# Attention with 8 features a head: scores in four 32-row strips

## The chip, the cores and the metric

The kernel runs on one core of a Trainium2 chip. A core has a matrix engine (TensorE, PE in the profile) that writes only to PSUM, three engines for elementwise work (VectorE as DVE, ScalarE as ACT, GpSimd as POOL) and a queue engine for transfers (SyncE, SP). Each engine runs its own instructions in order and waits for the others through semaphores. PSUM has eight banks of 512 float32 numbers in each of 128 partitions. The metric is the device time of the whole kernel in microseconds.

## The reference

Eight layers stand one after another, each added to `x` (64 items of 64 tokens with 128 features), each on layer-normed tokens. The change touches the two that have 16 heads of 8 features. In the first of them the queries come from the tokens and the keys and values from a context; in the second (a latent attention) all come from the tokens, half of a head's features are turned by a position angle, and a causal mask holds.

```python
# third cross attention: 16 heads of 8
q = (x @ wq + bq).reshape(B, SQ, 16, 8)
k = (y @ wk + bk).reshape(B, SKV, 16, 8)
v = (y @ wv + bv).reshape(B, SKV, 16, 8)
attn = softmax(einsum('bqhd,bkhd->bhqk', q, k) / sqrt(8))
out = einsum('bhqk,bkhd->bqhd', attn, v).reshape(B, SQ, 128) @ wo + bo
...
# latent attention: 16 heads of 4 plain and 4 turned features
kk = concat([k, k_rope], -1); qq = concat([q, q_rope], -1)
scores = where(causal, einsum('bqhd,bkhd->bhqk', qq, kk) / sqrt(8), min)
y = einsum('bhqk,bkhd->bqhd', softmax(scores), v) @ W_o
```

## The kernel before

Tokens are worked on in 32 tiles of 128 (two items of 64). Both attentions run through one function, `narrow_attention`, called with the tag `l2xa` (no mask) and `mlaa` (causal mask). Queries and keys stand with the 128 features in the partitions, all heads below one another. A head has only 8 of the 128 rows, so the keys of a tile are spread first: `own` (L2284) writes 16 copies of the tile's keys, each multiplied by a 0/1 column that leaves one head's rows, 4 heads by VectorE and 12 by GpSimd. Then one matmul per item and half of the heads (L2302) contracts over all 128 rows: the queries of one item (64 columns, so one column half of the array) are the weights and 8 spread heads (512 columns) stream through. Item 0 uses the left half of the array and item 1 the right half. The scores of a tile fill banks 0 and 1 (`S`), 8 heads in each; every bank has its own signals, so a bank's work can go on when the other isn't done. With a mask, a bfloat16 matmul of the identity and the mask (L2299) goes into each bank first.

VectorE takes each head's maximum (L2397) and subtracts it (L2401), bank by bank; ScalarE takes the exponential (L2359); TensorE turns the probabilities two heads at a time (`turn`, L2311, 8 transposes into banks 2 and 3); ScalarE copies them out (L2378); TensorE weighs the values with them (`weigh`, L2323, 16 matmuls into bank 4 or 5, two extra columns give the sums); VectorE divides (L2408, L2411); TensorE turns the heads (`turn_heads`, L2330) and projects them (`project`, L2335); VectorE adds the rows to `x` and takes their statistics (L2419, L2421).

The order on each engine is written out by hand as a slot that is repeated 32 times (`over_tiles`; four slots before and after a loop of four): TensorE in slot t does turn(t), scores(t+2), turn_heads(t-1), weigh(t), project(t-1). Nothing but the semaphore waits moves it.

Of the kernel before, what the change touches and what calls it, by code (L numbers as in the profile page):

```python
# [11 lines left out]
F32 = mybir.dt.float32  # L12
# [6 lines left out]
P = 128  # L19
D = 128  # L20
# [53 lines left out]
class Core:  # L74


    def __init__(self, nc, ctx, dram):
        self.nc, self.dram = nc, dram

        def sb(name, shape, dt=F32):  # L80
# [20 lines left out]
        self.ps = [ctx.enter_context(nc.psum_tensor(f"bank{2 * i}_{2 * i + 1}", [P, 2, 512], F32))  # L101
                   for i in range(3)]
# [2106 lines left out]
VCOLS = H // 2 * PAIR  # L2209


class Narrow:


    def __init__(self, k, ctx, tag):
# [6 lines left out]
        self.own = sb("own", [P, H])  # L2222
# [4 lines left out]
    def load(self, sp, k, own):  # L2227
        sp.dma_start(self.own[:, :], k.dram[own]).then_inc(self.masks_in, 16)
        sp.dma_start(self.parity[:, :], k.dram["const_parity"]).then_inc(self.masks_in, 16)
# [16 lines left out]

def narrow_attention(k, tag, nw, wo, mask, load_next):
# [3 lines left out]
    own_dve = 4  # L2251
    with ExitStack() as ctx:
# [15 lines left out]
        S, T, O = k.ps  # L2268
        queries_ready, values_ready = sem("queries_ready"), sem("values_ready")
        own0_ready, own1_ready = sem("own0_ready"), sem("own1_ready")  # L2270
# [7 lines left out]

        def own(eng, u, s, hs, ready):

            after(eng, scored, 2 * u - 2)
            kt = nw.k[:, bass.ds(u * P, P)].rearrange("p (a n) -> p a n", a=1).to_broadcast(
                [P, hs.stop - hs.start, P])
            eng.tensor_tensor(keys[s % 2][:, hs, :], kt, spread(nw.own[:, hs], P), ALU.mult).then_inc(ready, 1)  # L2284

# [5 lines left out]
        def _(pe):  # L2291
            def scores(u, s):
                pe.wait_ge(queries_ready, u + 1)
                pe.wait_ge(own0_ready, u + 1)
                pe.wait_ge(own1_ready, u + 1)
                for j in range(2):
                    after(pe, shifted, 2 * u - 1 + j)
                    if mask is not None:
                        pe.matmul(S[:, j, :], k.identb[:, :], mask, start=True, stop=True)  # L2299
                    for b in range(2):  # L2300
                        rows = slice(b * SEQ, (b + 1) * SEQ)
                        last = pe.matmul(S[rows, j, :], queries[s % 2][:, rows],  # L2302
                                         keys[s % 2][:, 8 * j:8 * j + 8, rows], start=mask is None,
                                         stop=True, skip_group_check=mask is not None)
                    last.then_inc(scored, 1)

            def turn(t, s):
                pe.wait_ge(exp_ready, t + 1)
                after(pe, probT_ready, t)
                for p in range(H // 2):  # L2310
                    last = pe.transpose(T[:, p // 4, (p % 4) * P:(p % 4 + 1) * P],  # L2311
                                        prob[s % 2][:, 2 * p:2 * p + 2, :].rearrange("p h k -> p (h k)"),
                                        k.ident[:, :])
                last.then_inc(turned, 1)

            def weigh(t, s):
                pe.wait_ge(probT_ready, t + 1)
                pe.wait_ge(values_ready, t + 1)
                after(pe, heads_ready, t - 1)
                for p in range(H // 2):  # L2320
                    for b in range(2):
                        rows = slice(b * SEQ, (b + 1) * SEQ)
                        last = pe.matmul(O[rows, s % 2, p * PAIR:(p + 1) * PAIR], probT[:, p, rows],  # L2323
# [3 lines left out]
            def turn_heads(t, s):  # L2327
                pe.wait_ge(heads_ready, t + 1)
                after(pe, headsT_ready, t)
                pe.transpose(k.r7[:, 0:P], heads[s % 2][:, :], k.ident[:, :]).then_inc(heads_turned, 1)  # L2330

            def project(t):
                pe.wait_ge(headsT_ready, t + 1)
                after(pe, updated, t)
                pe.matmul(k.r6[:, 0:D], headsT[:, :], wo, start=True, stop=True).then_inc(projected, 1)  # L2335
# [15 lines left out]
            over_tiles(pe, slot)  # L2351
            turn_heads(TILES - 1, 3)
# [3 lines left out]
        def _(act):  # L2356
            def exp(u, s):
                act.wait_ge(shifted, 2 * u + 2)
# [3 lines left out]
            def copy_values(u, s):  # L2362
                after(act, weighed, u - 1)
                act.copy(values[s % 2][:, :, :], nw.v[:, bass.ds(u * 2, 2), :]).then_inc(values_ready, 1)

            for u in range(AHEAD):
                copy_values(u, u)
            exp(0, 0)

            def copy_headsT(t):  # L2370
                act.wait_ge(heads_turned, t + 1)
                after(act, projected, t)
                act.copy(headsT[:, :], k.r7[:, 0:P]).then_inc(headsT_ready, 1)
# [12 lines left out]

            over_tiles(act, slot)
            copy_headsT(TILES - 1)

        @block.vector  # L2390
        def _(dve):
            def softmax(u, s):
                scores = [S[:, j, :].rearrange("p (h k) -> p h k", k=SEQ) for j in range(2)]
# [644 lines left out]
```

## Time and profile before

| | us |
|---|---|
| median of 3 runs (2152.10 to 2156.82) | 2156.44 |
| span of the profiled execution | 2154.3 |
| TensorE busy | 1808.5 (84%) |
| VectorE busy | 1336.1 (62%) |
| ScalarE busy | 759.2 (35%) |
| GpSimd busy | 548.4 (25%) |
| 8-feature attention without mask, from 885.5 to 1044.5 | 159.0 |
| the one with mask, from 1128.3 to 1310.6 | 182.3 |

The profiled execution's own time is its span, from the first to the last instruction; the median of the timed runs is 2.1 us above it. The busy shares are means over stages of different kinds. The two stages of the change are 341 us together, 16% of the span. In a stage of 32 equal tiles the number to look for is the pitch, from one tile's instruction to the same one of the next tile.

### The profile page before, as it was taken

To read this page: it belongs to the slowest core of one execution; us is meant where nothing else is said; L and a number is where in the kernel's file an instruction comes from. 1 tells how busy PE (TensorE), PEld (TensorE's weight loads), DVE (VectorE), ACT (ScalarE), POOL (GpSimd) and SP (SyncE) were. 2 spreads that over 40 slices of the span, in tenths; PEclk is the share of its full clock that TensorE was granted. 3 is DMA by queue.
4 is the path that set the end of the run, shared out by engine and by line. 5 is a ranking of instruction groups with operands and counts; after the bars stand their busy time and mean duration, and the time that the engine had idled before them with its cause. 6 is when DMAs were issued, how large, how long until landed. Compare 5 with 4: busy or idle time off the path is not lost. (4 is left out here: it accounts for less than half of the span.)

```text
span 2154.3 us, 44217 instructions
## 1 busy us (share of the span) xinstructions
PE 1808.5 (84%) x16191; PEld 1195.4 (55%) x16192; DVE 1336.1 (62%) x2840; ACT 759.2 (35%) x1190; POOL 548.4 (25%) x567
## 2 busy tenths in 40 slices
PE   5999999979367587899499996999799999992495
PEld 4566666643235375466254554888466666651264
DVE  4555565543777835699766885777556565553255
ACT  2333333332464542256213554222233333331121
POOL 1112212100013122466146550000212112123443
PEclk9999999999559687899798998999799999996798
DMA  7000000000000000100001000000200000005113
GB/s 184 2 2 0 0 0 0 1 20 0 11 1 1 6 0 1 33 1 0 3 9 29 0 0 1 1 0 0 79 2 1 0 0 0 0 1 113 46 47 108
DMA packets 54129, 37.91 MB, mean 18 GB/s; under 512 B 11570, under 2 KB 50708, under 8 KB 53908
## 3 DMA queue, kind: packets, MB, share of 16 engines
q1 hardware_dynamic: 51732, 31.92, 6.2%
q0 software_dynamic: 2304, 4.74, 0.7%
q8 instruction: 60, 0.98, 0.2%
q14 instruction: 33, 0.27, 0.0%
HBM read 27.17 MB, written 9.47 MB: 17 GB/s over the span
## 5 line engine op out<-in xcount | busy, mean ns | idle before, releaser
L346 POOL TENSOR_TENSOR l0x_prob<-l0x_prob,l0x_share 128x1024 f32<-128x1024 f32 x32 | 60.8, 1901 | 324.7 <-DVE l0x_share L341 324.7
L346 POOL TENSOR_TENSOR l3x_prob<-l3x_prob,l3x_share 128x1024 f32<-128x1024 f32 x32 | 60.8, 1901 | 323.4 <-DVE l3x_share L341 323.4
L909 PE MATMUL bank<-l2f_xnT,odd 128*128 (+1 forms) x512 | 134.8, 387 | 0.6 <-DVEq L2794 0.6
L485 PE MATMUL bank<-l0x_xnT,l0x_m 128*96 128x256 f32 x512 | 125.8, 398 | 2.2 <-ACT l0x_qh L495 2.2
L485 PE MATMUL bank<-l3x_xnT,l3x_m 128*96 128x256 f32 x512 | 125.3, 396 | 2.2 <-ACT l3x_qh L495 2.2
L285 PE MATMUL bank<-l0x_w,l0x_keys 128*64 128x512 f32 x512 | 123.3, 602 | 3.6 <-ACT l0x_values L293 3.6
L285 PE MATMUL bank<-l3x_w,l3x_keys 128*64 128x512 f32 x512 | 122.5, 599 | 3.6 <-ACT l3x_values L293 3.6
L485 PEld LDWEIGHTS bank<-l0x_xnT,l0x_m 128*96 128x96 f32 x512 | 77.3, 165 | 60.9 <-issue 23.8
L485 PEld LDWEIGHTS bank<-l3x_xnT,l3x_m 128*96 128x96 f32 x512 | 77.3, 165 | 60.8 <-issue 23.8
L2284 POOL TENSOR_TENSOR l2xa_keys<-l2x_k_all,l2x_own 128x1536 f32<-128x1536 f32 x32 | 88.5, 2766 | 79.1 <-PE bank L2302 44.5
L2284 POOL TENSOR_TENSOR mlaa_keys<-mla_k_all,mla_own 128x1536 f32<-128x1536 f32 x32 | 88.5, 2766 | 66.6 <-PE bank L2302 66.3
L936 ACT ACTIVATE l2f_silu<-bank 128x256 f32<-128x256 f32 x128 | 49.1, 383 | 129.5 <-PE bank L909 129.5
L909 PEld LDWEIGHTS bank<-l2f_xnT,odd 128*128 128x128 f32 x512 | 89.3, 194 | 8.0 <-DVEq L2794 0.8
L924 PEld LDWEIGHTS bank<-odd,l2f_hidden 128*128 128x128 f32 x512 | 76.4, 194 | 18.5 <-DVE l2f_hidden L955 11.0
L924 PE MATMUL bank<-odd,l2f_hidden 128*128 128x128 f32 x512 | 80.6, 281 | 6.5 <-DVE l2f_hidden L955 6.4
L1587 DVE TENSOR_TENSOR l3f_hidden<-bank,spare 128x512 f32<-128x512 f32 x40 | 27.7, 692 | 91.5 <-PE bank L1501 91.5
L955 DVE TENSOR_TENSOR l2f_hidden<-l2f_silu,bank 128x256 f32<-128x256 f32 x128 | 53.6, 419 | 43.3 <-ACT l2f_silu L936 41.0
L976 DVE SCALAR_TENSOR_TENSOR spare<-bank,l2f_weight,spare 128x128 f32 (+1 forms) x256 | 77.3, 343 | 1.5 <-PE bank L924 1.3
L321 DVE TENSOR_REDUCE l3x_top<-bank 128x16 f32<-128x1024 f32 x32 | 39.2, 1224 | 62.7 <-PE bank L258 62.7
L321 DVE TENSOR_REDUCE l0x_top<-bank 128x16 f32<-128x1024 f32 x32 | 39.2, 1224 | 62.6 <-PE bank L258 62.6
L2302 PE MATMUL bank<-mlaa_keys,mlaa_queries 128*64 128x512 f32 x256 | 73.9, 657 | 0.0
L2302 PE MATMUL bank<-l2xa_keys,l2xa_queries 128*64 128x512 f32 x256 | 66.8, 645 | 8.2 <-POOL l2xa_queries L2446 4.5
(458 smaller groups left out, 4213.7 us busy)
## 6 DMA issues: line engine op xcount, KB each, us to landing
odd<-in_L_ffn_w SPq DMA_DIRECT2D x2, 1408.0 KB, 8.4
expert_rows<-l3f_blank SPq DMA_DIRECT2D x1, 2580.0 KB, 21.7
l3f_rows<-expert_rows SPq DMA_DIRECT2D x40, 64.5 KB, 1.8
odd<-in_L_ffn_W SPq DMA_DIRECT2D x10, 256.0 KB, 5.8
x<-in_x SPq DMA_DIRECT2D x4, 512.0 KB, 7.9
odd<-in_L_ffn_W SPq DMA_DIRECT2D x1, 2048.0 KB, 9.3
spare<-in_L_ffn_b SPq DMA_DIRECT2D x1, 2048.0 KB, 7.2
l3f_blank<-expert_results SPq DMA_DIRECT2D x4, 512.0 KB, 6.1
```

Of the source, the lines that this page charges most:

```text
L285: last = pe.matmul(a.V[par * SEQ:(par + 1) * SEQ, j, :], a.keys[s % 2][:, b * SEQ:(b + 1) * SEQ], w[:, j, :, par, :], start=True, stop=True)
L321: dve.tensor_reduce(a.top[s % 2][:, :], scores, AX.X, ALU.max).then_inc(a.top_ready, 1)
L346: pool.tensor_tensor(a.prob[s % 2][:, :, :], a.prob[s % 2][:, :, :], a.share[s % 2][:, :].rearrange("p (h a) -> p h a", a=1).to_broadcast( ...
L485: last = pe.matmul(bank[0:C, e * GT:(e + 1) * GT], f.m[:, 8 * hh + 2 * j + e, :], a.xnT[g][:, :], start=True, stop=True)
L909: last = pe.matmul(out, self.up[:, e, c * P:(c + 1) * P], moving, start=True, stop=True)
L924: last = pe.matmul(out, self.hidden[par][:, c, j * P:(j + 1) * P], self.down[:, e, c, :], start=c == 0, stop=c == self.chunks - 1)
L936: act.activation(self.silu[par][:, :], banks[:, 0, 0:GT], ACT.Silu).then_inc(self.silu_ready, 1)
L955: dve.tensor_tensor(self.hidden[par][:, 0, :], self.silu[par][:, :], k.ps[par][:, 1, 0:GT], ALU.mult).then_inc(self.hidden_ready, 1)
L976: last = dve.scalar_tensor_tensor(xt, k.ps[2][:, par, j * D:(j + 1) * D], w, xt, ALU.mult, ALU.add)
L1587: dve.tensor_tensor(hidden[s][:, :], k.ps[0][:, s % 2, :], b1[:, bass.ds(e, 1), :].rearrange("p a f -> p (a f)"), ALU.add).then_inc(biased, 1)
L2284: eng.tensor_tensor(keys[s % 2][:, hs, :], kt, spread(nw.own[:, hs], P), ALU.mult).then_inc(ready, 1)
L2302: last = pe.matmul(S[rows, j, :], queries[s % 2][:, rows], keys[s % 2][:, 8 * j:8 * j + 8, rows], start=mask is None, stop=True, skip_grou ...
```

## The change

Four heads now share a strip of 32 rows of the array. Only 4 copies of a tile's keys are written (each has one head of every strip), all by GpSimd. A tile's scores are 8 matmuls of 32 rows, 64 columns of weights and 256 streamed columns, one for each item and strip. Each strip has a bank: the scores take 256 columns in banks 0 to 3, the turned probabilities bank 4 alone, the weighed values bank 5 alone, the turned heads bank 6, the projection bank 7. The two signals of the scores become one, with one maximum and one subtraction over 1024 columns. A tile's turning is cut into two parts of 4 transposes that use the same bank in turn, with two copies by ScalarE; `probT` has two buffers. weigh(t-1) stands in slot t and turn_heads, project and update two slots late. For the latent attention the features are ordered head by head (4 plain, 4 turned), so its weights are copied in strided pieces and the tables of angles repeat every 8 rows.

```diff
-        keys = [sb(f"keys{i}", [D, H, P]) for i in range(2)]
+        keys = [sb(f"keys{i}", [D, IN_STRIP, P]) for i in range(2)]
-        probT = sb("probT", [P, H // 2, P])
+        probT = [sb(f"probT{i}", [P, H // 2, P]) for i in range(2)]
-        S, T, O = k.ps
+        S, T, O = k.banks[:, 0:STRIPS, 0:IN_STRIP * SEQ], k.banks[:, 4, :], k.banks[:, 5, 0:VCOLS]
...
             def scores(u, s):
                 pe.wait_ge(queries_ready, u + 1)
-                pe.wait_ge(own0_ready, u + 1)
-                pe.wait_ge(own1_ready, u + 1)
-                for j in range(2):
-                    after(pe, shifted, 2 * u - 1 + j)
-                    if mask is not None:
-                        pe.matmul(S[:, j, :], k.identb[:, :], mask, start=True, stop=True)
-                    for b in range(2):
-                        rows = slice(b * SEQ, (b + 1) * SEQ)
-                        last = pe.matmul(S[rows, j, :], queries[s % 2][:, rows],
-                                         keys[s % 2][:, 8 * j:8 * j + 8, rows], start=mask is None,
-                                         stop=True, skip_group_check=mask is not None)
-                    last.then_inc(scored, 1)
+                pe.wait_ge(own_ready, u + 1)
+                after(pe, shifted, u)
+                if mask is not None:
+                    for r in range(STRIPS):
+                        pe.matmul(S[:, r, :], k.identb[:, :], mask, start=True, stop=True)
+                for b in range(2):
+                    items = slice(b * SEQ, (b + 1) * SEQ)
+                    for r in range(STRIPS):
+                        strip = slice(r * STRIP, (r + 1) * STRIP)
+                        last = pe.matmul(S[items, r, :], queries[s % 2][strip, items],
+                                         keys[s % 2][strip, :, items], start=mask is None, stop=True,
+                                         skip_group_check=mask is not None)
+                last.then_inc(scored, 1)
...
             def slot(t, s):
-                turn(t, s)
+                turn(t, s, 0)
                 if not is_last(t, AHEAD):
                     scores(t + AHEAD, (s + AHEAD) % 4)
-                before = not (isinstance(t, int) and t == 0)
-                if before:
-                    turn_heads(t - 1, (s + 3) % 4)
-                weigh(t, s)
-                if before:
-                    project(t - 1)
+                if started(t, 2):
+                    turn_heads(t - 2, (s + 2) % 4)
+                turn(t, s, 1)
+                if started(t, 1):
+                    weigh(t - 1, (s + 3) % 4)
+                if started(t, 2):
+                    project(t - 2)
...
             def slot(t, s):
-                act.wait_ge(turned, t + 1)
-                after(act, weighed, t)
-                act.copy(probT[:, :, :], T[:, :, :].rearrange("p a (c q) -> p (a c) q", q=P)).then_inc(
-                    probT_ready, 1)
                 if not is_last(t):
                     exp(t + 1, (s + 1) % 4)
-                if not (isinstance(t, int) and t == 0):
-                    copy_headsT(t - 1)
-                if not is_last(t, AHEAD):
-                    copy_values(t + AHEAD, (s + AHEAD) % 4)
+                copy_probT(t, s, 0)
+                if started(t, 2):
+                    copy_headsT(t - 2)
+                copy_probT(t, s, 1)
+                copy_values(t, s)
...
-                for j in range(2):
-                    dve.wait_ge(scored, 2 * u + 1 + j)
-                    dve.tensor_reduce(top[s % 2][:, heads_of[j]], scores[j], AX.X, ALU.max).then_inc(top_ready, 1)
-                after(dve, turned, u - 1)
-                for j in range(2):
-                    dve.wait_ge(top_ready, 2 * u + 1 + j)
-                    dve.tensor_tensor(prob[s % 2][:, heads_of[j], :], scores[j],
-                                      spread(top[s % 2][:, heads_of[j]], SEQ), ALU.subtract).then_inc(shifted, 1)
+                dve.wait_ge(scored, u + 1)
+                dve.tensor_reduce(by_strip, scores, AX.X, ALU.max).then_inc(top_ready, 1)
+                dve.wait_ge(top_ready, u + 1)
+                after(dve, turned, 2 * u - 2)
+                dve.tensor_tensor(prob[s % 2][:, :, :].rearrange("p (r a) k -> p r a k", r=STRIPS), scores,
+                                  by_strip.rearrange("p r (a o) -> p r a o", o=1).to_broadcast(
+                                      [P, STRIPS, IN_STRIP, SEQ]), ALU.subtract).then_inc(shifted, 1)
...
             def slot(t, s):
-                if not is_last(t, AHEAD + 1):
-                    own(dve, t + AHEAD + 1, (s + AHEAD + 1) % 4, slice(0, own_dve), own0_ready)
                 if not is_last(t, AHEAD):
                     softmax(t + AHEAD, (s + AHEAD) % 4)
-                divide(t, s)
-                if not (isinstance(t, int) and t == 0):
-                    update(t - 1)
+                if started(t, 1):
+                    divide(t - 1, (s + 3) % 4)
+                if started(t, 2):
+                    update(t - 2)
...
             def stage(u, s):
-                own(pool, u, s, slice(own_dve, H), own1_ready)
+                after(pool, scored, u - 1)
+                kt = nw.k[:, bass.ds(u * P, P)].rearrange("p (a n) -> p a n", a=1).to_broadcast(
+                    [P, IN_STRIP, P])
+                pool.tensor_tensor(keys[s % 2][:, :, :], kt, spread(nw.own[:, :], P), ALU.mult).then_inc(
+                    own_ready, 1)
...
-        causal = outer.enter_context(nc.sbuf_tensor("mla_causal", [P, 512], BF16))
+        causal = outer.enter_context(nc.sbuf_tensor("mla_causal", [P, IN_STRIP * SEQ], BF16))
```

On TensorE, in the attention without mask, one slot (t = 2) stood like this before (keys: the spread keys; prob, probT: the probabilities and their turned copy; a name such as bank_3 is a PSUM tensor, by its last bank):

```order
L2311 MATMUL bank_3<-ident,l2xa_prob 128x128 x8
L2302 MATMUL bank_1<-l2xa_keys,l2xa_queries 64x512 x4
L2330 MATMUL bank<-ident,l2xa_heads 128x128
L2323 MATMUL bank_5<-l2xa_values,l2xa_probT 64x18 x16
L2335 MATMUL bank<-even,l2xa_headsT 128x128
```

and one slot (t = 2), with the first part of the next, stands like this now (all of banks 0 to 5 are one tensor, so bank_5 names any of them):

```order
L2314 MATMUL bank_5<-ident,l2xa_prob 128x128 x4
L2304 MATMUL bank_5<-l2xa_keys,l2xa_queries 64x256 x8
L2333 MATMUL bank<-ident,l2xa_heads 128x128
L2314 MATMUL bank_5<-ident,l2xa_prob 128x128 x4
L2326 MATMUL bank_5<-l2xa_values,l2xa_probT 64x18 x16
L2338 MATMUL bank<-even,l2xa_headsT 128x128
L2314 MATMUL bank_5<-ident,l2xa_prob 128x128 x4
```

The second half of the turning stands behind the scores and the turned heads of another tile, and the weighing that follows it is of the tile before.

On VectorE, same stage, one slot (t = 1) before (share: the reciprocal sums; heads: the divided heads):

```order
L2284 TENSOR_TENSOR l2xa_keys0<-l2x_k_all,l2x_own 128x512
L2397 TENSOR_REDUCE l2xa_top1<-bank0_1 128x8 x2
L2401 TENSOR_TENSOR l2xa_prob1<-bank0_1,l2xa_top1 128x512 x2
L2408 RECIPROCAL l2xa_share1<-bank4_5 128x16
L2411 TENSOR_TENSOR l2xa_heads1<-bank4_5,l2xa_share1 128x128
L2419 TENSOR_TENSOR x<-x,bank6 128x128
L2421 BN_STATS stats<-x 128x6
```

and one (t = 3) now:

```order
L2406 TENSOR_REDUCE l2xa_top1<-bank0_5 128x16
L2409 TENSOR_TENSOR l2xa_prob1<-bank0_5,l2xa_top1 128x1024
L2417 RECIPROCAL l2xa_share0<-bank0_5 128x16
L2420 TENSOR_TENSOR l2xa_heads0<-bank0_5,l2xa_share0 128x128
L2428 TENSOR_TENSOR x<-x,bank7 128x128
L2430 BN_STATS stats<-x 128x6
```

The spreading is gone from VectorE, the softmax is two instructions in place of four, and the division belongs to the tile one slot back.

## Rows read from the trace of the kernel before

**Rows 1.** Page, its first line: span.
```profile
span 2154.3 us, 44217 instructions
```
**Rows 2.** Windows: stretch, its length, busy us of each engine, clock, DMA share.
```profile
910.00:1034.00 124.00, 124.00 (x1404) 76.41 (x1402) 113.31 (x251) 74.48 (x112) 79.93 (x54) 1.00 0.00 1
1150.00:1300.00 150.00, 150.00 (x1543) 82.18 (x1541) 120.08 (x259) 77.11 (x116) 84.59 (x56) 1.00 0.00 0
...
400.00:500.00 100.00, 86.91 (x680) 49.52 (x677) 45.12 (x89) 32.05 (x46) 10.56 (x13) 0.97 0.05 11
...
600.00:700.00 100.00, 67.19 (x567) 45.48 (x566) 72.60 (x165) 50.20 (x88) 25.41 (x38) 0.77 0.00 1
```
**Rows 3.** Timeline, no mask: start, length, engine, line, operation, count, idle before.
```profile
955.86 1.94 PE L2302 MATMUL bank<-l2xa_keys,l2xa_queries 128*64 128x512 f32 x8
...
957.72 0.33 PE L2330 MATMUL bank<-ident,l2xa_heads 128*128 128x128 f32 x1
...
957.98 1.11 PE L2323 MATMUL bank<-l2xa_values,l2xa_probT 128*64 128x18 f32 x32
...
959.03 0.49 PE L2335 MATMUL bank<-even,l2xa_headsT 128*128 128x128 f32 x2
...
959.35 1.04 PE L2311 MATMUL bank<-ident,l2xa_prob 128*128 128x128 f32 x8
...
960.32 1.94 PE L2302 MATMUL bank<-l2xa_keys,l2xa_queries 128*64 128x512 f32 x8
...
964.11 0.25 DVE L2408 RECIPROCAL l2xa_share<-bank 128x16 f32<-128x16 f32 x1
...
965.24 0.73 DVE L2284 TENSOR_TENSOR l2xa_keys<-l2x_k_all,l2x_own 128x512 f32<-128x512 f32 x1
```
**Rows 4.** L2302 within 955.9 to 956.0, then within 954 to 960.
```profile
L2302 PE MATMUL bank<-l2xa_keys,l2xa_queries x2: 643/643/643, 955.9 to 955.9; 128*64 128x512 f32 x2
...
L2302 PE MATMUL bank<-l2xa_keys,l2xa_queries x8: 592/592/643, 955.9 to 957.2; 128*64 128x512 f32 x8
```
**Rows 5.** Timeline, the attention with mask: masks and scores of two tiles.
```profile
1219.70 0.38 PE L2299 MATMUL bank<-mla_causal,identb 128*128 128x512 bf16 x1
...
1220.01 1.08 PE L2302 MATMUL bank<-mlaa_keys,mlaa_queries 128*64 128x512 f32 x4
...
1225.16 1.08 PE L2302 MATMUL bank<-mlaa_keys,mlaa_queries 128*64 128x512 f32 x4
```
**Rows 6.** Timeline, stage before the masked attention: float32 matmuls over the whole array.
```profile
1083.86 1.02 PE L2683 MATMUL bank<-mla_xnT,mla_full 128*128 128x512 f32 x2
...
1084.72 1.02 PE L2685 MATMUL bank<-mla_xnT,mla_full 128*128 128x512 f32 x2
```
**Rows 7.** Timeline, first layer's attention: its softmax over 1024 columns.
```profile
303.86 2.08 PE L258 MATMUL bank<-l0x_keys,l0x_qh 96*64 96x64 f32 x64
...
305.78 1.89 PE L285 MATMUL bank<-l0x_w,l0x_keys 128*64 128x512 f32 x8
305.99 1.22 DVE L321 TENSOR_REDUCE l0x_top<-bank 128x16 f32<-128x1024 f32 x1 [2.42 <-PE bank L258]
307.25 1.22 DVE L324 TENSOR_TENSOR l0x_prob<-bank,l0x_top 128x1024 f32<-128x1024 f32 x1
```
**Rows 8.** Groups by line, ScalarE: a copy of 512 columns out of PSUM.
```profile
L724 ACT COPY l2x_xnT<-bank 128x512 f32<-128x512 f32 x8 | 4.7, 585 | 13.1 <-PE bank L716 13.1
```
**Rows 9.** Timeline, end of the attention without mask: ScalarE's chain.
```profile
1036.28 1.01 ACT L2378 COPY l2xa_probT<-bank 128x1024 f32<-128x1024 f32 x1 [0.85 <-PE bank L2311]
1037.19 1.06 ACT L2359 ACTIVATE l2xa_prob<-l2xa_prob 128x1024 f32<-128x1024 f32 x1
...
1037.35 1.11 PE L2323 MATMUL bank<-l2xa_values,l2xa_probT 128*64 128x18 f32 x32 [0.89 <-ACT l2xa_probT L2378]
```
**Rows 10.** Timeline, start of the attention without mask, and GpSimd in mid-stage.
```profile
889.00 3.68 PE L2302 MATMUL bank<-l2xa_keys,l2xa_queries 128*64 128x512 f32 x8 [4.52 <-POOL l2xa_queries L2446]
...
957.98 2.75 POOL L2284 TENSOR_TENSOR l2xa_keys<-l2x_k_all,l2x_own 128x1536 f32<-128x1536 f32 x1 [1.48 <-PE bank L2302]
```

More of the change, by code:

```diff
@@ L100, in __init__ @@
         self.odd = sb("odd", [P, self.odd_words])
-        self.ps = [ctx.enter_context(nc.psum_tensor(f"bank{2 * i}_{2 * i + 1}", [P, 2, 512], F32))
-                   for i in range(3)]
+        self.banks = ctx.enter_context(nc.psum_tensor("bank0_5", [P, 6, 512], F32))
+        self.ps = [self.banks[:, 2 * i:2 * i + 2, :] for i in range(3)]
         self.r6 = ctx.enter_context(nc.psum_tensor("bank6", [P, 512], F32))
@@ L2209 @@
 VCOLS = H // 2 * PAIR
+STRIP, STRIPS = 32, 4
+IN_STRIP = H // STRIPS
 class Narrow:
@@ L2221, in __init__ @@
         self.v = sb("v_all", [P, BATCH, VCOLS])
-        self.own = sb("own", [P, H])
+        self.own = sb("own", [P, IN_STRIP])
         self.parity = sb("parity", [P, 16])
@@ L2244, in values_vector, with started @@
         return dve.tensor_tensor(v, bank.rearrange("p (c n) -> p c n", n=16), mask, ALU.mult)
+def started(t, n):
+    return not (isinstance(t, int) and t < n)
 def narrow_attention(k, tag, nw, wo, mask, load_next):
@@ L2277, in narrow_attention @@
         AHEAD = 2
[L2279 to L2284, printed above, removed]
         @block.sync
@@ L2316, in weigh @@
             def weigh(t, s):
-                pe.wait_ge(probT_ready, t + 1)
+                pe.wait_ge(probT_ready, 2 * t + 2)
                 pe.wait_ge(values_ready, t + 1)
-                after(pe, heads_ready, t - 1)
+                after(pe, heads_ready, t)
                 for p in range(H // 2):
@@ L2322, in weigh @@
                         rows = slice(b * SEQ, (b + 1) * SEQ)
-                        last = pe.matmul(O[rows, s % 2, p * PAIR:(p + 1) * PAIR], probT[:, p, rows],
+                        last = pe.matmul(O[rows, p * PAIR:(p + 1) * PAIR], probT[s % 2][:, p, rows],
                                          values[s % 2][:, b, p * PAIR:(p + 1) * PAIR], start=True, stop=True)
@@ L2334, in project @@
                 after(pe, updated, t)
-                pe.matmul(k.r6[:, 0:D], headsT[:, :], wo, start=True, stop=True).then_inc(projected, 1)
+                pe.matmul(update_rows, headsT[:, :], wo, start=True, stop=True).then_inc(projected, 1)
             for u in range(AHEAD):
@@ L2357, in exp, with copy_probT, copy_values @@
             def exp(u, s):
-                act.wait_ge(shifted, 2 * u + 2)
+                act.wait_ge(shifted, u + 1)
                 act.activation(prob[s % 2][:, :, :], prob[s % 2][:, :, :], ACT.Exp, scale=scale).then_inc(
                     exp_ready, 1)
[L2362 to L2368, printed above, removed]
+            def copy_probT(t, s, part):
+                act.wait_ge(turned, 2 * t + part + 1)
+                if part == 0:
+                    after(act, weighed, t - 1)
+                act.copy(probT[s % 2][:, 4 * part:4 * part + 4, :], T.rearrange("p (c q) -> p c q", q=P)).then_inc(
+                    probT_ready, 1)
+            def copy_values(t, s):
+                after(act, weighed, t - 1)
+                act.copy(values[s % 2][:, :, :], nw.v[:, bass.ds(t * 2, 2), :]).then_inc(values_ready, 1)
             def copy_headsT(t):
@@ L2890, in shape_constants @@
     feature = np.arange(P)
-    head = np.arange(H)
-    own8 = (feature[:, None] // (D // H) == head).astype(np.float32)
-    own4 = ((feature[:, None] % 64) // HH == head).astype(np.float32)
+    own = ((feature[:, None] // 8) % IN_STRIP == np.arange(IN_STRIP)).astype(np.float32)
     position = np.arange(SEQ, dtype=np.float32)
@@ L2897, in shape_constants @@
     cos, sin = np.ones((P, SEQ), np.float32), np.zeros((P, SEQ), np.float32)
-    cos[64:], sin[64:] = np.tile(np.cos(angle), (H, 1)), np.tile(np.sin(angle), (H, 1))
+    rotary = feature % 8 >= HH
+    cos[rotary], sin[rotary] = np.tile(np.cos(angle), (H, 1)), np.tile(np.sin(angle), (H, 1))
     query = feature[:, None] % SEQ
```

64 lines of the change are left out of this document (36 added, 28 removed).

## The prediction

> **What bounds the kernel now.** I read the page's span first [rows 1], then the busy time by stretch [rows 2], then the timeline of single tiles in the two changed stages [rows 3, 5]. In the middle of both stages TensorE is busy in all of the stretch, 124.00 of 124.00 us and 150.00 of 150.00 us, at the full 2.4 GHz; VectorE has 113.31 of 124.00 (91%) in the first and 120.08 of 150.00 (80%) in the second [rows 2]. A busy TensorE can hide waits, so I checked the timeline: scores at 955.86, turned heads at 957.72, weighing at 957.98, projection at 959.03, turning at 959.35, scores again at 960.32, and none of these rows names an idle time before it [rows 3]. So the pitch without mask is 4.46 us and all of it is TensorE: scores 1.86, turned heads 0.26, weighing 1.05, projection 0.32, turning 0.97. With mask the pitch is 1225.16 - 1220.01 = 5.15 us [rows 5].
>
> **What two overlapping matmuls look like.** A float32 matmul over the whole array with 512 columns takes 1084.72 - 1083.86 = 0.86 us and leaves two records, 0.43 us each [rows 6]; 256 columns are then 0.21 a record. The four score matmuls of a tile leave eight records, which at 0.43 would be 3.44 us, and they take 1.86: two records start together at 955.9, the last at 957.2 [rows 4]. So the left and the right column half already work at once: four steps of 0.43 = 1.72, and 0.14 until the next instruction.
>
> **The change, part by part.**
>
> *Scores.* Eight matmuls, sixteen records of 0.21 us. Strips that work side by side aren't shown by any row, so I bound S, the time from the first score to TensorE's next instruction. Below: all eight at once, 0.43 + 0.14 = 0.57. Above: one at a time, 16 x 0.21 + 0.14 = 3.55. Between them stands the feeding of weights: the weighing puts 32 loads and matmuls through in 1.05 us, 0.033 each [rows 3]; sixteen take 0.5, and the last pair's second record would end about 0.9 to 1.1 after the first start. Four at once (two strips by two halves) give the same: 2 x 0.43 + 0.14 = 1.0. I take 0.9, since the halves overlap fully in rows 4 and the loads are the nearest limit.
>
> The Trainium skill ("TensorE: Matmul & The Clock Gate", Part 3, The mechanism) says that different tiles of the array run at once about 4 ns apart, which by the estimate 0.57 + 7 x 0.004 would make S 0.60 and the sum below -66 us. The same section says that matmuls start and end strictly in program order; the halves of rows 4 start together although the first one's second record stands between them, so the trace speaks for a looser order. By the strict rule the second record of each strip would hold up the next strip; that is the second rival below.
>
> *One score buffer and one signal.* Before, bank 0 could be refilled while bank 1 was being subtracted. Now the next scores wait for the whole subtraction, and the maximum waits for all scores. I write down each ring and take the longest as the new pitch.
>
> - Ring 1, VectorE alone: maximum to subtraction 1.26, subtraction 1.22 [rows 7], then reciprocal, division, update and statistics 965.24 - 964.11 = 1.13 [rows 3]. Sum 3.61. The spreading on VectorE (0.73 a tile) and two of four softmax starts are gone.
> - Ring 2, scores and softmax: subtraction ends, TensorE starts 0.06 later (as the weighing does 0.06 after the copy's end at 1037.29 [rows 9]), S, then 0.21 from TensorE's next start to the maximum (305.78 to 305.99 [rows 7]), then 1.26 + 1.22. Sum S + 2.75 = 3.65.
> - Ring 3, over two tiles: subtraction, 0.03, exponential 1.06 less 0.10 (the engine starts its next that much before the end: copy 1.01 long, next 0.91 later [rows 9]), half copy 0.585 [rows 8], 0.06, half turning 0.49, weighing 1.05, projection 0.32, half turning 0.48, the next but one scores S, 0.21, softmax 2.48. Sum 6.67 + S = 7.57 for two tiles, 3.79 for one. This is the price of the single turning bank: the second half waits for the copy of the first.
> - Ring 4, TensorE alone: S + 2.60 = 3.50.
>
> So the pitch without mask becomes 3.79: (4.46 - 3.79) x 32 = **-21.4 us**. TensorE stops being the bound; the chain exponential, copy, turning is late next, just ahead of rings 1 and 2.
>
> *With mask.* Four masks of 256 columns in place of two of 512: the same columns. One mask of 512 took 1220.01 - 1219.70 = 0.31 to the scores [rows 5], 0.21 for its columns and 0.10 around them; now all 1024 columns stand together ahead of the scores, 0.43 + 0.10 = 0.53. That is added to S: ring 2 is 4.18, ring 3 4.05, ring 4 4.03. Pitch 4.18: (5.15 - 4.18) x 32 = **-31.0 us**.
>
> *GpSimd and ScalarE* stay hidden. GpSimd writes 4 heads instead of 12; even at the old 2.75 [rows 10] it would fit into the pitch. ScalarE is busy 74.48 of 124.00 us [rows 2], 2.7 us a tile; the copy cut in two adds 2 x 0.585 - 1.01 = 0.16, so it has 2.9 us to do in 3.8. If this cover were gone the pitch would still be no more than those 2.9 us.
>
> *Ends.* The first scores waited 4.52 us for GpSimd [rows 10]; with a third of the heads they start up to 1.9 us earlier in each stage. One more slot at the end adds up to 2 us. I count 0, within 4 us for both stages together. The strided weight copies and the angle tables keep their element counts: 0.
>
> **Sum.** 2154.3 - 21.4 - 31.0 = 2101.9 for the span; the median before lies 2.1 above the span, so **2104 us**. With S = 0.57 it is -26.9 - 40.5 = -67, 2089; with S = 1.1, -18.4 - 24.6 = -43, 2113; with the ends, 2085 to 2117 is the forecast's own range.
>
> **Rivals.**
> 1. *Strips overlap in part*, S 1.1 to 1.7 (a queue for each column half, in which a strip's second record holds up the next strip, gives 5 x 0.21 + 0.14 = 1.2). At 1.4 ring 2 gives 4.15 and 4.68: -25 us, 2131. For it: no row shows strips at once. Against: the halves pass each other in rows 4.
> 2. *Strips don't gain time, and the single buffer costs* (slower). Place: scores on TensorE; price: ring 2 at S + 2.75. If only the halves overlap, S = 1.86 as before, the pitches are 4.61 and 5.14, +4.5 us, 2161; with strict order, S = 9 x 0.21 + 0.14 = 2.06, +17 us, 2174. It decides from S = 1.79 on, where both stages together gain nothing. If nothing overlaps, S = 3.55: 6.30 and 6.83, +113 us, 2269. For it: the softmax is exposed behind the scores. Against: a part of the array already works beside another.
> 3. *The clock falls* because TensorE waits in each tile: at half clock ring 4 alone would be 7.0 and 8.1, some +175 us. A stretch with TensorE busy for 67 of 100 us shows 0.77 of the clock, one with 87 of 100 shows 0.97 [rows 2]; here 3.50 of 3.79 us stay busy, so I give it little.
>
> **How the numbers follow.** Forecast 0.66; rival 1 0.13; rival 2 with halves or strict order 0.11, with nothing overlapping 0.05; rival 3 0.02; the rest, mishaps in waits that no row shows, 0.03. Two in ten may lie outside: the range goes from 2083 to 2142, the forecast's own and most of rival 1. About 0.2%, 4.3 us, is what a measurement here can tell from no change: faster is the forecast and rival 1, 0.79; within 0.2% is the mild end of rival 2, 0.05; slower the rest, 0.16.
>
> **What would show it.** Right: sixteen score records a tile, several with one start, turned heads 0.6 to 1.1 us after the first score; pitches near 3.8 and 4.2; TensorE with a wait for ScalarE's copy ahead of the second half turning without mask, and for VectorE's subtraction with mask. Wrong: score records that start one behind another at 0.21, a maximum that begins over 1.7 us after the first score, or a granted clock below 0.95 in these stages.

## The result and the profile after

The change takes 2096.47 us (median of 4 runs, 2095.11 to 2098.75) against 2154.27 before (2151.99 to 2156.82): ratio 0.9737, 95% interval 0.9723 to 0.9751, faster by 58 us (57 by the ratio). The forecast was 2104, the range 2083 to 2142.

The page of the changed kernel, its span:

```profile
span 2095.7 us, 45213 instructions
```

The span is 58.6 us shorter than that of [rows 1]. From the first spreading of keys to the last statistics the stage without mask took 135.0 us (159.0 before) and the masked one 143.4 (182.3 before): together -62.9, and +4.3 elsewhere. Its windows in mid-stage, columns as in [rows 2]:

```profile
905.00:1005.00 100.00, 91.32 (x1554) 65.77 (x1553) 88.35 (x157) 68.83 (x132) 33.08 (x52) 0.99 0.00 1
1140.00:1230.00 90.00, 89.25 (x1396) 62.73 (x1395) 75.87 (x135) 59.96 (x111) 28.00 (x44) 1.00 0.00 0
```

TensorE is no longer busy all of the time without mask (91 of 100 us), and its granted clock stayed at 0.99 and 1.00 there. In the first tiles of that stage it was low in both kernels: 0.53 from 890 to 900 us and 0.50 from 900 to 905 here, 0.58 and 0.68 in the kernel before. When it rises differs from run to run: from 905 to 915 us it was 0.87 here and 0.63 in change_again below, whose stage took 2.2 us longer.

Next the score line alone, as in [rows 4]: what lies within 954.62 to 954.7, then within 954.55 to 955.2.

```profile
L2304 PE MATMUL bank<-l2xa_keys,l2xa_queries x8: 424/425/426, 954.6 to 954.6; 32*64 32x256 f32 x8
...
L2304 PE MATMUL bank<-l2xa_keys,l2xa_queries x16: 373/400/426, 954.6 to 954.9; 32*64 32x256 f32 x16
```

Eight records of 0.42 us stand side by side, the first record of each of the eight matmuls; before, two did. All sixteen have started by 954.9. The timeline of one tile without mask, against [rows 3]:

```profile
951.67 1.23 DVE L2406 TENSOR_REDUCE l2xa_top<-bank 128x16 f32<-128x1024 f32 x1
953.04 1.22 DVE L2409 TENSOR_TENSOR l2xa_prob<-bank,l2xa_top 128x1024 f32<-128x1024 f32 x1
...
954.29 1.06 ACT L2366 ACTIVATE l2xa_prob<-l2xa_prob 128x1024 f32<-128x1024 f32 x1 [0.57 <-DVE l2xa_prob L2409]
...
954.60 0.23 PEld L2304 LDWEIGHTS bank<-l2xa_keys,l2xa_queries 32*64 32x64 f32 x16 [0.17 <-issue]
954.60 0.69 PE L2304 MATMUL bank<-l2xa_keys,l2xa_queries 32*64 32x256 f32 x16
...
955.09 0.29 DVE L2430 BATCH_NORM_STATS2 stats<-x  x1
...
955.22 0.33 PE L2333 MATMUL bank<-ident,l2xa_heads 128*128 128x128 f32 x1
955.26 0.57 ACT L2373 COPY l2xa_probT<-bank 128x512 f32<-128x512 f32 x1
955.40 1.23 DVE L2406 TENSOR_REDUCE l2xa_top<-bank 128x16 f32<-128x1024 f32 x1
...
955.88 0.66 PE L2314 MATMUL bank<-ident,l2xa_prob 128*128 128x128 f32 x4 [0.33 <-ACT l2xa_probT L2373]
...
956.46 1.11 PE L2326 MATMUL bank<-l2xa_values,l2xa_probT 128*64 128x18 f32 x32
...
957.83 0.60 PE L2314 MATMUL bank<-ident,l2xa_prob 128*128 128x128 f32 x4
...
958.36 0.69 PE L2304 MATMUL bank<-l2xa_keys,l2xa_queries 32*64 32x256 f32 x16
...
959.29 1.23 DVE L2406 TENSOR_REDUCE l2xa_top<-bank 128x16 f32<-128x1024 f32 x1 [0.19 <-PE bank L2304]
...
1004.47 1.23 DVE L2406 TENSOR_REDUCE l2xa_top<-bank 128x16 f32<-128x1024 f32 x1
1005.73 1.23 DVE L2409 TENSOR_TENSOR l2xa_prob<-bank,l2xa_top 128x1024 f32<-128x1024 f32 x1
```

S, from the first score to the turned heads, is 0.62 us where scores took 1.86. From maximum to maximum it is 955.40 - 951.67 = 3.73 in this tile and 959.29 - 955.40 = 3.89 in the next. The wait of 0.19 us in front of 959.29 comes back in every fourth tile, the first of each pass through the loop of four slots; four tiles in mid-stage take 15.1 us, so the mean pitch is 3.78.

Two rings are nearly equal here. One is the prediction's ring 3: the exponential starts 0.03 us after the subtraction's end, the copy follows it, TensorE waits 0.33 us for the copy ahead of the second half turning, and from there to the scores at 958.36 no row of TensorE names a wait. The maximum at 955.40 then starts 0.11 after the end drawn for the scores (955.29), as it does with mask, where it waits for them. The other is VectorE's own work, whose last row ends at 955.38. It ends before the maximum starts; where VectorE has no time to spare, in keys_on_vector below, each maximum starts 0.08 before that end. So in such tiles the chain over the copy brings the scores last, and VectorE is about 0.1 us behind it. Only in the tile after each late one does VectorE alone set the start.

The last two rows are for later: there the step from maximum to subtraction is 1.26, at 951.67 it is 1.37. With mask, against [rows 5]:

```profile
1181.27 0.61 PE L2299 MATMUL bank<-mla_causal,identb 128*128 128x256 bf16 x4
1181.81 0.69 PE L2304 MATMUL bank<-mlaa_keys,mlaa_queries 32*64 32x256 f32 x16
1182.42 0.33 PE L2333 MATMUL bank<-ident,mlaa_heads 128*128 128x128 f32 x1
1182.60 1.23 DVE L2406 TENSOR_REDUCE mlaa_top<-bank 128x16 f32<-128x1024 f32 x1 [0.27 <-PE bank L2304]
...
1183.97 1.22 DVE L2409 TENSOR_TENSOR mlaa_prob<-bank,mlaa_top 128x1024 f32<-128x1024 f32 x1
...
1184.78 0.60 PE L2314 MATMUL bank<-ident,mlaa_prob 128*128 128x128 f32 x4
...
1185.34 0.60 PE L2299 MATMUL bank<-mla_causal,identb 128*128 128x256 bf16 x4
...
1185.87 0.69 PE L2304 MATMUL bank<-mlaa_keys,mlaa_queries 32*64 32x256 f32 x16
```

The pitch is 4.06 in three tiles of four and 3.98 in the fourth, 4.04 in the mean. VectorE now waits 0.23 to 0.35 us in each tile for the scores. The subtraction ends at 1185.19 and the masks of the next tile start 0.15 later; TensorE shows no idle time there because the half turning before them is drawn 0.60 long, though early_masks below starts its masks 0.43 after the same row. A small wait can hide in a matmul's modelled end.

The start of the stage, against [rows 10]: the spreading takes 1.04 us, and TensorE's first wait fell from 4.52 to 2.35 us.

```profile
887.14 1.04 POOL L2455 TENSOR_TENSOR l2xa_keys<-l2x_k_all,l2x_own 128x512 f32<-128x512 f32 x1 [35.44 <-POOLq L2495]
...
888.47 0.69 PE L2304 MATMUL bank<-l2xa_keys,l2xa_queries 32*64 32x256 f32 x16 [2.35 <-POOL l2xa_queries L2457]
```

### The profile page after: what moved, and what is told of

It reads as the page before. It is cut to its first block and busy times, and to the rows that moved or that the text cites. A ratio compares the mean times of both kernels' runs of the same rounds, so it can differ in the third digit from the quotient of the medians.

```text
span 2095.7 us, 45213 instructions
## 1 busy us (share of the span) xinstructions
PE 1740.3 (83%) x16767; PEld 1192.2 (57%) x16768; DVE 1282.2 (61%) x2648; ACT 759.5 (36%) x1254; POOL 433.6 (21%) x567
## 5 line engine op out<-in xcount | busy, mean ns | idle before, releaser
L495 DVE COPY l0x_qh<-bank 96x512 f32<-96x512 f32 x64 | 43.5, 680 | 45.0 <-PE bank L485 45.0
L495 DVE COPY l3x_qh<-bank 96x512 f32<-96x512 f32 x64 | 43.5, 680 | 45.0 <-PE bank L485 45.0
L305 PEld LDWEIGHTS bank<-l0x_values,l0x_probT 128*64 128x64 f32 x1024 | 58.2, 137 | 18.9 <-issue 18.9
L305 PEld LDWEIGHTS bank<-l3x_values,l3x_probT 128*64 128x64 f32 x1024 | 58.1, 137 | 18.9 <-issue 18.9
```

The costliest lines, as they stand in the source:

```text
L305: last = pe.matmul(a.k.r6[rows, 0:D], a.probT[:, p, rows], a.values[s % 2][:, b, p, :], start=p == 0, stop=p == H // 2 - 1)
L495: copy(a.qh[g][:, h:h + 2, :], (a.k.r6, a.k.r7)[j % 2][0:C, :].rearrange("c (e q) -> c e q", e=2)).then_inc(ready, 1)
```

## The experiments

Theory: strips that work side by side shrink S, and with it every ring that the scores stand in. Rivals: the gain is GpSimd's shorter spreading, or the later weighing, and not the strips. All edits are made to the changed kernel; the kernel before took 2155.57, 2155.78 and 2156.78 us in the first three sessions and 2155.8 in the last.

**one_strip: all eight score matmuls in one strip of rows.**

```diff
-                        strip = slice(r * STRIP, (r + 1) * STRIP)
+                        strip = slice(0, STRIP)
```

> All eight score matmuls of a tile read rows 0 to 31, so strips can't overlap and only the column halves can (the scores are then those of strip 0 alone). Theory (overlapping strips are what pays, and the softmax is exposed behind the scores): the scores take 1.86 us a tile instead of 0.62; pitch without mask S + 2.92 = 4.78, with mask 5.31, so +74 us on 2096, about 2170, slower than before. Rival (the gain comes from the new order and from taking the spreading off VectorE): at most +10 us, under 2106.

Measured: 2502.98 us (2501.8 to 2505.56), ratio 1.1612 (1.1583 to 1.1642). Its window in the stage without mask:

```profile
910.00:1200.00 290.00, 290.00 (x1708) 193.02 (x1707) 102.82 (x171) 82.54 (x145) 34.39 (x54) 0.50 0.00 0
```

The timeline of its scores in that stretch:

```profile
1000.22 5.44 PE L2304 MATMUL bank<-l2xa_keys,l2xa_queries 32*64 32x256 f32 x16
1005.59 0.47 PE L2333 MATMUL bank<-ident,l2xa_heads 128*128 128x128 f32 x1
```

The direction holds, the size doesn't: the granted clock was 0.50 in the whole stage, though TensorE was busy 290.00 of 290.00 us. At that clock a record takes 0.427; S = 5.37 is 12.6 of them, not the 16 of no overlap and not 8 of two halves side by side (whole_rows_by_item below, in the same order, has 2.76 us at 0.21 a record, about 13). The run mixes two effects, so it can't price the strips.

**two_strips.**

```diff
-                        strip = slice(r * STRIP, (r + 1) * STRIP)
+                        strip = slice(r % 2 * STRIP, (r % 2 + 1) * STRIP)
```

> Strips 0 and 1 are used twice each (scores of strips 2 and 3 are replaced by those of 0 and 1), so four matmuls can run at once. Theory: scores 1.0 us a tile, pitches 3.92 and 4.45, +19 us, about 2115; the unmasked stage moves less (+6) since VectorE bounds it there, the masked one more (+13). Rival (VectorE covers the scores in both): 2096, no change.

Measured: 2216.58 us (2210.51 to 2228.82), ratio 1.0276 (1.0246 to 1.0306). Its windows, without mask and late in the masked stage:

```profile
900.00:1000.00 100.00, 100.00 (x897) 72.29 (x899) 53.29 (x89) 43.68 (x76) 19.08 (x30) 0.50 0.00 1
1290.00:1360.00 70.00, 66.63 (x1000) 49.02 (x1003) 53.86 (x96) 42.94 (x80) 20.03 (x32) 1.00 0.00 0
```

TensorE's timeline where the clock was full:

```profile
1332.71 1.10 PE L2304 MATMUL bank<-mlaa_keys,mlaa_queries 32*64 32x256 f32 x16
1333.74 0.33 PE L2333 MATMUL bank<-ident,mlaa_heads 128*128 128x128 f32 x1
...
1337.16 0.46 PE L2304 MATMUL bank<-mlaa_keys,mlaa_queries 32*64 32x256 f32 x4
```

At full clock S is 1.03 and the masked pitch 4.45, as expected; the total was missed because the clock stood at 0.50 in the stage without mask and in part of the other.

**whole_rows_by_item and whole_rows_paired: no strips, all 128 rows in every score matmul.** The operands keep the packed layout; the second also lets the two items of a strip follow each other, as the two column halves did before.

```diff
-                        strip = slice(r * STRIP, (r + 1) * STRIP)
+                        strip = slice(0, P)
```
```diff
-                for b in range(2):
-                    items = slice(b * SEQ, (b + 1) * SEQ)
-                    for r in range(STRIPS):
-                        strip = slice(r * STRIP, (r + 1) * STRIP)
+                for r in range(STRIPS):
+                    for b in range(2):
+                        items = slice(b * SEQ, (b + 1) * SEQ)
+                        strip = slice(0, P)
```

> As whole_rows_paired, with the change's order: for each item all four banks. Theory (a record that waits for its array half is passed only by records that stand close behind it): the halves overlap only near the middle of the sixteen records, 12 to 13 steps of 0.21 us, scores about 2.8 us a tile, pitches 5.7 and 6.25, about 2235. Rival (any record may pass): as whole_rows_paired, 2170.

> Every score matmul contracts over all 128 rows instead of its strip, for each bank both items in turn; bank layout, columns and order of the rest as in the change (a score is then the sum over four heads). No strips, only the column halves side by side. Theory (the strips are what pays): scores 1.86 us a tile at full clock, pitches 4.78 and 5.31, 2170, slower than before. Theory 2 (what slowed one_strip was the clock, which follows how many rows work): the clock stays at 1.00 here. Rival (the order and the relief of VectorE are the gain): under 2110.

Measured by item: 2222.45 us (2218.65 to 2229.94), ratio 1.0312 (1.0282 to 1.0343); paired: 2168.7 (2162.83 to 2175.83), ratio 1.0056 (1.0032 to 1.0079). TensorE's timeline by item:

```profile
953.32 2.83 PE L2304 MATMUL bank<-l2xa_keys,l2xa_queries 128*64 128x256 f32 x16 [0.18 <-DVE l2xa_prob L2409]
956.08 0.33 PE L2333 MATMUL bank<-ident,l2xa_heads 128*128 128x128 f32 x1
```

The paired kernel's timeline, with VectorE's maximum:

```profile
950.05 1.95 PE L2304 MATMUL bank<-l2xa_keys,l2xa_queries 128*64 128x256 f32 x16 [0.17 <-DVE l2xa_prob L2409]
951.93 0.33 PE L2333 MATMUL bank<-ident,l2xa_heads 128*128 128x128 f32 x1
952.04 1.22 DVE L2406 TENSOR_REDUCE l2xa_top<-bank 128x16 f32<-128x1024 f32 x1 [1.01 <-PE bank L2304]
...
954.68 0.44 PE L2304 MATMUL bank<-l2xa_keys,l2xa_queries 128*64 128x256 f32 x2
```

The clock was 1.00 from 905 to 1040 us in both. S is 2.76 and 1.88. The pitch of the tiles shown is 4.63 in the paired kernel, where the loop starts again, and 4.72 in the others; the mean without mask is 5.59 by item and 4.70 paired, where ring 2 (S + 2.75) gives 5.51 and 4.63. VectorE waits 1.01 us for the scores in the paired kernel. With mask the paired mean is 5.24. Before, it was 4.46 and 5.15. This settles the main question: with everything else of the change in place, GpSimd's shorter spreading and the later weighing with it, and no strips, the kernel is slower than before, by 0.6% even in the better order. By the ratios the strips are worth (1.0312 - 0.9737) x 2155 = 124 us in the order of the change, and (1.0056 - 0.9741) x 2155 = 68 us in pairs (paired_strips, next).

**paired_strips: the strips kept, only that order.**

```diff
-                for b in range(2):
-                    items = slice(b * SEQ, (b + 1) * SEQ)
-                    for r in range(STRIPS):
+                for r in range(STRIPS):
+                    for b in range(2):
+                        items = slice(b * SEQ, (b + 1) * SEQ)
```

> The eight score matmuls in another order: for each strip both items, instead of for each item all strips. Theory (all eight run at once, the order doesn't matter): scores 0.62 us a tile, 2096 within 5 us. Rival (only a few records ahead can pass a held one, so that order decides): scores 0.7 to 1.0 us, with mask +0.1 to +0.4 a tile, 2100 to 2115.

Measured: 2096.89 us (2095.38 to 2102.44), ratio 0.9741 (0.9725 to 0.9757). With strips the order makes no difference; without them it is worth 54 us.

**keys_on_vector: the spreading of keys moved to VectorE.** The line that moves:

```diff
-                pool.tensor_tensor(keys[s % 2][:, :, :], kt, spread(nw.own[:, :], P), ALU.mult).then_inc(
+                dve.tensor_tensor(keys[s % 2][:, :, :], kt, spread(nw.own[:, :], P), ALU.mult).then_inc(
```

> The four copies of the keys are spread by VectorE instead of GpSimd, one instruction of about 0.73 us a tile. Theory (VectorE has no free time without mask, 0.33 us a tile with mask): pitch without mask 3.73 + 0.73 = 4.46, with mask 4.46, so +23 and +13 us, about 2132. Rival (the ring of exponential, copy and turning bounds the unmasked stage, as the prediction had it, and VectorE has room): +10 us or less in all.

Measured: 2122.73 us (2121.55 to 2128.99), ratio 0.9848 (0.9823 to 0.9873). VectorE's timeline:

```profile
953.74 0.77 DVE L2437 TENSOR_TENSOR l2xa_keys<-l2x_k_all,l2x_own 128x512 f32<-128x512 f32 x1
954.43 1.21 DVE L2406 TENSOR_REDUCE l2xa_top<-bank 128x16 f32<-128x1024 f32 x1
```

The maximum starts 954.43 - 953.74 = 0.69 us after the spreading does and 0.08 before the end drawn for it. These 0.69 us lengthen the mean pitch without mask from 3.78 to 4.36 and with mask from 4.04 to 4.32, where 4.46 was expected for both; by the ratios the kernel takes (0.9848 - 0.9737) x 2155 = 24 us more, where the theory had 36. So VectorE alone needs about 4.36 - 0.69 = 3.67 a tile without mask: it had 0.1 us of room in the change, not more. The rival, that it had plenty, falls; but the run doesn't make VectorE the bound of the change, since a ring just ahead of it would show the same.

**weigh_same_slot: weighing, turned heads, projection, division and update back one tile, the rest of the change kept.** ScalarE's copies move with them. From TensorE's part:

```diff
-                if started(t, 2):
-                    turn_heads(t - 2, (s + 2) % 4)
+                if started(t, 1):
+                    turn_heads(t - 1, (s + 3) % 4)
...
+                weigh(t, s)
-                    weigh(t - 1, (s + 3) % 4)
```

> Strips and banks as in the change, but weighing, turned heads, projection, division and update stand where they stood before (weigh(t) in slot t, the rest one slot late). Theory (the weighing one tile later hides the second copy): TensorE waits 0.11 + 0.58 + 0.06 = 0.75 us a tile more; pitches 4.0 to 4.3 and 4.3 to 4.8, +16 to +42 us, 2112 to 2138. Rival (TensorE is no longer the bound, so the place of the weighing is worth nothing): 2092 to 2100.

Measured: 2158.43 us (10 runs, 2147.7 to 2172.94), ratio 1.0024 (0.9999 to 1.0049): the whole gain is gone, (1.0024 - 0.9737) x 2155 = 62 us. TensorE's timeline in the masked stage:

```profile
1200.72 0.69 PE L2304 MATMUL bank<-mlaa_keys,mlaa_queries 32*64 32x256 f32 x16
...
1202.89 1.11 PE L2326 MATMUL bank<-mlaa_values,mlaa_probT 128*64 128x18 f32 x32 [0.68 <-ACT mlaa_probT L2369]
...
1205.22 0.47 PE L2304 MATMUL bank<-mlaa_keys,mlaa_queries 32*64 32x256 f32 x8
```

The stage without mask by windows:

```profile
900.00:970.00 70.00, 58.58 (x807) 41.80 (x806) 48.28 (x82) 36.49 (x68) 17.49 (x28) 0.78 0.00 1
970.00:1040.00 70.00, 57.47 (x825) 41.03 (x823) 49.02 (x83) 37.47 (x70) 16.56 (x26) 0.83 0.00 0
```

In its old place the weighing waits 0.68 us for the copy of its own tile, and the masked pitch is 4.50 in place of 4.06. Without mask TensorE is busy for only 82 to 84% of the stretch, and the clock was granted at 0.78 and 0.83 in the mean: that stage's 32 subtractions span 157.0 us in place of 118.9, 38 of the 62 lost. Where the clock was full in that stage (1016 to 1030 us) the pitch is 4.50 too. At the full clock the waits would thus cost about (4.50 - 3.78 + 4.50 - 4.04) x 32 = 38 us in both stages together, inside the 16 to 42 that I had expected; the rest of the 62 goes with the clock. So the gain needs the later weighing as well as the strips. No run gives the kernel before the later weighing alone.

**change_again, wait_first, early_masks: where the last tenths go.** wait_first exchanges two waits between maximum and subtraction; early_masks also cuts the subtraction in two, so that half of the masks can start earlier (of its edit, TensorE's part is shown).

```diff
-                dve.wait_ge(top_ready, u + 1)
                 after(dve, turned, 2 * u - 2)
+                dve.wait_ge(top_ready, u + 1)
```
```diff
-                after(pe, shifted, u)
+                for j in range(2):
+                    after(pe, shifted, 2 * u - 1 + j)
...
+                        for r in (2 * j, 2 * j + 1):
```

> The change once more, on the same chip as the three kernels below: all theories 2096 within 5 us.

> VectorE waits for the turning of the tile two back before it waits for its own maximum, so that the register arithmetic of that wait runs beside the maximum. Theory (the step from maximum to subtraction is 1.37 us and not 1.26 because of this arithmetic, and lies in the bound of both stages): pitches 3.73 to 3.63 and 4.06 to 3.96, -6 us against the change, 2090. Rival (the 0.11 us is the signal of the maximum itself, or is hidden): 2096, no change.

> As wait_first, and the subtraction is cut in two halves with a signal each; with mask TensorE puts the masks of strips 0 and 1 into their banks after the first half. Theory (with mask the ring subtraction, masks, scores, maximum is the bound): 0.3 to 0.4 us a tile off the masked pitch, 4.06 to about 3.70, where VectorE's own sum is next; unmasked as wait_first: -11 and -3, 2082. Rival (TensorE or ScalarE is close behind, or two halves cost VectorE more): 2090 to 2096.

Measured: 2101.2 us (2098.81 to 2102.76) for the change, 2102.38 (2097.49 to 2105.02) for wait_first, 2097.32 (2095.95 to 2104.02) for early_masks, ratios 0.9746, 0.9748 and 0.9738 with intervals that overlap: no gain that the times can tell. In wait_first the step fell only to 1.33, and the mean pitches to 3.75 and 4.00: some 2 us in all. In early_masks TensorE's timeline has the masks right behind the half turning, and this pitch is 1184.99 - 1180.93 = 4.06 all the same; it alternates with 3.89, 3.98 in the mean against 4.04, where 3.70 was the theory:

```profile
1180.93 0.69 PE L2305 MATMUL bank<-mlaa_keys,mlaa_queries 32*64 32x256 f32 x16
...
1182.07 0.66 PE L2315 MATMUL bank<-ident,mlaa_prob 128*128 128x128 f32 x4 [0.20 <-ACT mlaa_probT L2374]
...
1184.03 0.60 PE L2315 MATMUL bank<-ident,mlaa_prob 128*128 128x128 f32 x4
1184.46 0.60 PE L2300 MATMUL bank<-mla_causal,identb 128*128 128x256 bf16 x4
1184.99 0.69 PE L2305 MATMUL bank<-mlaa_keys,mlaa_queries 32*64 32x256 f32 x16
```

TensorE's own work with its wait for the copy stands just behind ring 2, so the earlier masks gain next to nothing.

**flat_two_banks and flat_wait_first: is the 0.11 us in the shape of VectorE's operands?**

```diff
-                scores = S.rearrange("p r (a k) -> p r a k", k=SEQ)
+                scores = k.banks[:, 0:2, :].rearrange("p b (a k) -> p (b a) k", k=SEQ)
```

> Open is why the step from the maximum to the subtraction is 1.37 us in the changed stages and 1.26 in the first layer. Here VectorE reads two whole banks as 16 rows of 64 columns, as the first layer does, in place of four half banks in four groups; it leaves out the scores of strips 2 and 3 and reads in their place whatever stands in the other halves of banks 0 and 1. Elements, instructions, waits and the work of every other engine stay. Theory (the four-dimensional pattern costs the 0.1 us): the step falls to 1.26, the masked pitch from 4.06 to 3.95, the unmasked one from 3.73 to 3.65, where the chain exponential, copy, turning takes over (6.67 + 0.62 over two tiles); sum -6 us, 2091. Rival (the cost lies in what stands around the two instructions in this loop): the step stays at 1.33 to 1.37 and the time at 2097 within 4.

> The same edit (VectorE reads banks 0 and 1 whole, strips 2 and 3 left out) with the two waits between maximum and subtraction exchanged as well, which alone had moved the step by 0.04. If the pattern is the cause, 1.26 or a little less, 2088 to 2092; if pattern and waits share it, only this one reaches 1.26 and the other stands near 1.31; if neither, 1.33 and 2097 within 4.

Measured: 2099.72 us (2095.88 to 2101.45), ratio 0.9735 (0.9718 to 0.9751), and 2103.06 (2101.1 to 2105.04), ratio 0.9757 (0.974 to 0.9773). VectorE's timeline in the first:

```profile
949.15 1.22 DVE L2405 TENSOR_REDUCE l2xa_top<-bank 128x16 f32<-128x1024 f32 x1
950.51 1.22 DVE L2408 TENSOR_TENSOR l2xa_prob<-bank,l2xa_top 128x1024 f32<-128x1024 f32 x1
```

The steps stay at 1.36 here and 1.33 in the second (953.65 to 954.98): the theory of the shape falls. Reading all 64 steps of the change then showed where the time sits: in the masked stage the first 6 tiles and the last 2 have 1.26, the 24 between them 1.36 to 1.37, and those 24 are the softmaxes that the loop issues with counts held in registers. So the cost goes with the looped code between the two instructions. The first layer's softmax, looped too, keeps 1.26 in its 32 steps; its second wait counts u - 1, where this one counts 2u - 2. That the multiplication is what costs would fit both, but no run has it alone, and in wait_first the looped and the unlooped tiles alike show 1.33, which it doesn't explain.

## Why the prediction was right, step by step

- **Strips side by side, S.** Right in kind and too careful in size: 0.62 measured, 0.9 taken, bounds 0.57 to 3.55. I let the weights' feeding decide, 0.033 a load from the weighing; the sixteen loads of the scores took 0.23 us together, 0.014 each in the mean. The lower bound was nearly the answer. The Trainium skill ("TensorE: Matmul & The Clock Gate", Part 3, The mechanism) lets different tiles run at once, and the estimate 0.60 by its 4 ns agrees with 0.62. Its strict order of starts and ends does not agree: eight first records start before any second one. The whole-row runs show a limited reach instead, 2.76 by item against 1.88 in pairs.
- **Ring 3, the bound without mask.** Right as the next bound, "just ahead" of VectorE: the chain over the copy brings the scores last. The pitch is 3.78 in the mean against 3.79, the gain (4.46 - 3.78) x 32 = 21.8 us against 21.4. That it fits so closely is luck: S was 0.28 too large, and other terms were too small. By the rows after, the chain takes 0.03 + 0.97 + 0.62 + 0.58 + 1.05 + 0.32 + 0.53 + 0.62 + 0.18 + 1.37 + 1.22 = 7.49 over two tiles, 3.75 for one, where the forecast's terms with S = 0.62 give (6.67 + 0.62) / 2 = 3.65. The step to the subtraction is 1.37 in the loop, and I read 1.26 from a stage with another loop; the half turnings take 0.58 and 0.53, not 0.49 and 0.48. The late maximum of every fourth tile, 0.13 us more, brings 3.75 to 3.78 and stood in no ring.
- **Ring 1, VectorE.** Taken as 3.61; 3.73 between the two maxima shown, and about 3.67 by keys_on_vector. It is the next limit, 0.1 us behind.
- **Ring 2 with mask.** Right as the bound. The masks took 0.54 (0.53 taken), the wake after the subtraction 0.15 (0.06), the step 1.37 (1.26), S 0.62 (0.9): 0.15 + 0.54 + 0.61 + 0.18 + 1.37 + 1.22 = 4.07, measured 4.06 (4.04 in the mean), 4.18 forecast. Errors of opposite sign partly cancel. Gain (5.15 - 4.04) x 32 = 35.5 against 31.0.
- **GpSimd, ScalarE, ends.** GpSimd's spreading fell from 2.75 to 1.04 us and stays hidden. The stages lost 62.9 us where the pitches give 57.3: the ends gave 5.6, past the 4 allowed. The +4.3 outside the two stages isn't explained; runs of the changed kernel's variants differ by as much there (GpSimd's first spreading starts between 883.6 and 887.1 us).
- **Rival 1**, partial overlap, would have shown S from 1.1; it is 0.62. **Rival 2** is what the change would be without strips: whole_rows_paired has S = 1.88 and 2168.7 us, where I had put 2161 at 1.86; its mean pitches are 0.1 above the forecast's 4.61 and 5.14, about what the longer step adds. **Rival 3**, the clock, did not happen in the change's mid-stage but was priced too low at 0.02: three variants fell to it. Its reason, waits in each tile, fits weigh_same_slot alone; in one_strip and two_strips TensorE was busy all the time at 0.50. The clock fell where the weighing stood in its old place and where the scores used only one or two strips; in the change it held.

## What to carry to other kernels

When short contractions are put side by side in row strips, write down every ring that the scores stand in and charge the single buffer to it: here the ring through that buffer, at S = 1.88, costs more than the rest of the change brings, and only the strips pay for it. Move the consumer of a slow copy one tile later in the same change: here the wait of 0.68 us inside TensorE's tile cost 0.44 a tile with mask, and without mask the clock fell as well. Take a pitch over a whole pass of the loop, since one tile in four can differ. Read a step that repeats from the loop in which it will stand, not from a similar stage.

## What the runs showed of the hardware

- The granted clock stood at 0.50 (1.2 GHz) with TensorE busy 290.00 of 290.00 us when the scores used one strip, and at 0.50 in all of one stage and part of the other with two; with four strips (0.99, 1.00) or with all rows (1.00) it did not fall in mid-stage. TensorE busy all the time did not go with the full clock in every run.
- Matmuls on different parts of the array pass each other within a limited reach: sixteen whole-row records take 1.88 us when the two halves alternate and 2.76 when four of one half come first; four strips take 0.62 in either order. That each engine runs its instructions in order is not exact for TensorE: in the change eight first records start before any second one.
- Sixteen loads of 32 rows by 64 columns went by in 0.23 us, 0.014 each in the mean, where the weighing's loads of 128 rows went at 0.033. What makes the difference isn't shown: the weighing's matmuls also have only the two column halves to run in.
